# Two transformer layers on eight cores: softmax, taps, last expert pair and turn of the routing weights rearranged

## The chip, the cores and the metric

The kernel runs on the 8 cores of one Trainium2 chip. Each core takes one of the 8 batch entries (128 tokens of width 128); the cores exchange nothing. The time is that of the device in microseconds, of the slowest core. Lower is better.

## The reference

```python
x = x + tanh(g_xattn[0]) * L0_xattn(ctx, ctx, layernorm(x), mask, W_merge, b_merge)
x = x + tanh(g_ffn[0])   * L0_ffn(layernorm(x))
x = x + tanh(g_xattn[1]) * L1_xattn(layernorm(x), ctx, W_q, b_q, W_k, b_k, W_v, b_v)
x = x + tanh(g_ffn[1])   * L1_ffn(x)
```

- L0_xattn: scores of layernorm(x) against the 77 context rows, scaled by 1/sqrt(128), masked entries at -1e9, softmax, product with the context, product with W_merge, plus b_merge.
- L0_ffn: a depthwise convolution with 3 taps over tokens and a pointwise 128x128 product, silu, added to the input; a router with 8 experts of which the best 2 are taken (softmax over the two); every expert is silu(x W_e + b_e); the weighted sum goes through out_w and is added; root-mean-square norm; a feed-forward part of width 32 with gelu.
- L1_xattn: ordinary cross attention with 77 context rows.
- L1_ffn: 64 experts of width 64 (relu squared), sigmoid router with a correction bias, best 4 of 8 groups and best 8 experts, weights normalised and scaled by 2.5; a shared expert of width 256.

## The kernel before

The program is written engine by engine, and each engine's instructions run in the order in which they stand in its block. Engines meet only through named semaphores: `signal(..., name)` counts one up, `wait(engine, name)` stops everything queued behind it on that engine. There is no planner; the order is by hand.

Tokens lie on the 128 partitions, or features do where a tile's name ends in `_T`. All products are in float32; one matmul of the program shows as two PE instructions in the trace (and two weight loads), a transposition (`turn`, L608) as one. `keep_warm` (L616) issues products of ones whose result nobody reads.

Stages, in order of time:

- First softmax (DVE L456 to 471, ACT L364 to 366). PE makes `ksum` and `scores`. DVE takes the layernorm's mean out (`offset`), makes `masked` with its row maximum `top_score` in one operation (L460), then `shifted = (masked - top_score) * rstd` (L463), where `rstd` comes from POOL (L297). ACT scales the merge weight (`merge_raw`, L363) ahead of the exponential (L366), whose row sum goes to PSUM; DVE inverts it (L470) and scales (`att_n`, L471).
- Layer-0 attention out: `x1_ps` and its transpose; DVE copies the latter (`x1_T`, L481). PE then has the `KT` product (L646), the router's bias as a one-row product into `logits0_ps` (L648), and the three tap products (L653).
- Taps: ACT scales tap 2 (L382), DVE taps 1 and 0 (L485) and then `u` (L487), the layernormed x1. PE turns the three taps into `pw_ps` (L661) and `u` into `uT_ps` (L663), then makes the expert bias products, one row each, at rows 0, 32, 64 and 96 (L668). ACT makes the silu `s_T` (L385), DVE adds (`y_T`, L491).
- Layer-0 experts: router product (L671), four products of two experts each into `ez_ps` (L674), ACT silus `es` in SBUF (L394 to 398), DVE weights the first three pairs (L511), and the last pair is weighted by PE with diagonal matrices (L687).
- Feed-forward, layer-1 attention, then the layer-1 experts (L749 to 765): `raise_group(n)` makes group n of hidden activations (group 0 is the shared expert, the others are 8 experts wide, four 128-column blocks), ACT and POOL make relu and its square, DVE weights them with `c_T` into `hid` (L589), `lower(n)` multiplies by the down weights. Five banks hold raised groups in rotation. Behind group `TURN_AFTER` PE turns the routing weights `c_twice`, behind group `SHARED_AFTER` it makes the shared expert's down product, and `lower` runs `LOWER_BEHIND` groups behind.

Of the kernel before, what the change touches and what calls it, by code (L numbers as in the profile page):

```python
# [8 lines left out]
ALU = mybir.AluOpType  # L9
# [3 lines left out]
P = 128  # L13
# [4 lines left out]
PAD = -3.0e38  # L18
# [25 lines left out]
def flamingo_core(nc, core_in, head_in, kv_in, ffn_in, row_in, b_merge_in, expert_b, ffu_in, expert_T, up_w, down_w, out):  # L44
# [23 lines left out]
    TURN_AFTER, SHARED_AFTER, LOWER_BEHIND = 4, 5, 7  # L68
# [14 lines left out]
    with ExitStack() as ctx:  # L83
        def sb(name, shape, dt=F32):
            return ctx.enter_context(nc.sbuf_tensor(name, shape, dt))
# [47 lines left out]
        shifted = sb("shifted", [P, LK])  # L133
# [74 lines left out]
        ez_ps = [bank[4 + n][:, 0:PAIR] for n in range(PAIRS)]  # L208
        comb_ps, out_ffd_ps, hp_ps, ffd_ps, geluT_ps = (bank[2][:, 0:P], bank[3][:, 2 * P:2 * P + HID + 1], bank[3][:, 0:D + 1],
                                                        bank[4][:, 0:HID + 1], bank[5][0:HID, 0:P])  # L210
        V_ps, spare_ps, spare_high_ps = bank[6][0:LK, 0:D], bank[7][:, 0:2 * P], bank[0][:, 2 * P:]
# [6 lines left out]
        def sem(name):  # L218
# [19 lines left out]
            "ksum_done scores_done scores_read ln0_stats ln0_mean ln0_var ln0_rstd shifted_ready att_exp att_ready KT_done V_done KT_copied V_copied "  # L238
            "V_centred G_done G_copied x1_done WK_done WK_copied bqK_copied bias_ready conv_bias_ready "
            "ln1_ssq ln1_rstd x1T_done x1T_copied tap0_done tap1_done tap2_done u_ready tap0_scaled tap1_scaled tap2_scaled uT_done pw_done silu_ready y_ready yb_ready logits0_done "  # L240
            "mid_ready tanh_ready rw_ready diag_ready ez0_done ez1_done ez2_done ez3_done es0_ready es1_ready es2_ready es3_ready es4_ready "
# [17 lines left out]
        def wait(eng, name, value=1):  # L259
            eng.wait_ge(once[name], value)  # L260

        def signal(instruction, name):
            return instruction.then_inc(once[name], 1)
# [81 lines left out]
        def _(act):  # L345
# [18 lines left out]
            wait(act, "shifted_ready")  # L364
            wait(act, "scores_read")
            signal(a.activation(att[:], shifted[:], ACT.Exp, accum_out=total_ps), "att_exp")  # L366
# [15 lines left out]
            signal(a.activation(taps[:, KD - 1, :], tap_ps[KD - 1], ACT.Copy, scale=rstd[:, 1:2]), "tap2_scaled")  # L382
            wait(act, "pw_done")
# [11 lines left out]
            n = PAIRS - 1  # L395
            wait(act, f"ez{n}_done")
            signal(a.activation(es[:, 2 * n, :], ez_ps[n][:, 0:D], ACT.Silu), "es3_ready")
            signal(a.activation(es[:, 2 * n + 1, :], ez_ps[n][:, D:], ACT.Silu), "es4_ready")
# [28 lines left out]
        def _(dve):  # L427
# [32 lines left out]
            signal(v.tensor_tensor_reduce(masked[:], scores_ps, offset[:], 1.0, PAD, ALU.subtract, ALU.max, top_score[:]), "scores_read")  # L460
            wait(dve, "scores_read")
            wait(dve, "ln0_rstd")
            signal(v.tensor_scalar(shifted[:], masked[:], top_score[:], rstd[:, 0:1], ALU.subtract, ALU.mult), "shifted_ready")  # L463
# [22 lines left out]
            wait(dve, "x1_done")  # L486
            signal(v.tensor_scalar(u[:], x1_ps[:, 0:D], rstd[:, 1:2], None, ALU.mult), "u_ready")  # L487
# [112 lines left out]
        def _(pe):  # L600
# [15 lines left out]
            def keep_warm(n, dst=spare_ps, start=True):  # L616

                for _ in range(n):
                    mm(dst, bf16_ones[:, 0:P], bf16_ones, start=start, stop=True, skip_group_check=True)  # L619

            keep_warm(12)
# [24 lines left out]
            pe.wait_ge(row_loaded, 16)  # L647
            product(logits0_ps, ones_pp[0:1, :], row[0:1, R["r0b"]], stop=False)  # L648
# [3 lines left out]
            for k in (2, 1, 0):  # L652
                product(tap_ps[k], x1_T[:], pwk[:, k, :], f"tap{k}_done", start=k != 1)  # L653
# [12 lines left out]
            for n in range(PAIRS):  # L666
                at = slice(32 * n, 32 * n + 1)
                product(ez_ps[n], ones_pp[at, :], eb[at, :], stop=False)  # L668

# [3 lines left out]
            for n in range(PAIRS):  # L673
                product(ez_ps[n], y_T[:], expT[:, n * PAIR:(n + 1) * PAIR], f"ez{n}_done", start=False)  # L674
            wait(pe, "ffd_ready", 2)
            wait(pe, "silu_ready")
            product(out_ffd_ps, ffn[:, F["outw"]], ffd_n[:], "out_ffd_done")
            keep_warm(2, spare_high_ps, start=False)
# [153 lines left out]
```

## Time and profile before

| | us |
|---|---|
| median of 3 runs | 43.54 (43.48 to 43.56) |
| the profiled execution | 43.62 |
| its span, slowest core (4) | 41.8 |
| the other cores | 41.3 to 41.5 |
| PE busy | 37.0 (88%), 277 instructions |
| DVE, ACT, POOL busy | 23.1, 22.4, 12.5 |
| chain that ended last | PE 64%, DVE 11%, DMA 9%, ACT 3%, POOL 3%, issue 3% |

The span runs from the first to the last instruction of a core; what the time has beyond it lies before and after. PE is matrix multiplication, PEld its weight loads, which overlap with it. Ends of matmuls are modelled: products that follow each other without a gap overlap in the table, so their pitch (the distance of their starts) tells the cost, not their duration. The chain is followed back from the last instruction, at each step to what released it.

### The profile page before, as it was taken

Reading aid. Unit: us, or ns where it says so; the run is one execution under the profiler, and the core shown is the slowest. Engines: PE = TensorE matmul, PEld = TensorE weight load, DVE = VectorE, ACT = ScalarE, POOL = GpSimd, SP = SyncE. Lnnn points to the kernel's source line nnn. Section 1 sums busy time; section 2 is a strip of 40 time slices with the busy share of each in tenths; the row PEclk is TensorE's granted clock in tenths of the full one; section 3 lists DMA queues with packets and bytes.
Section 4 is the critical chain, followed back from the end, with each engine's and each line's share of the span. In section 5 each row is a group of like instructions: output and inputs, shape, how many; then the busy total and the mean of one; then the engine's idle time right before and its main releaser. Section 6 shows DMA issues by size and latency. Waiting matters only on the chain.

```text
span 41.8 us, 829 instructions; the slowest of 8 cores (41.3 to 41.8 us)
## 1 busy us (share of the span) xinstructions
PE 37.0 (88%) x277; PEld 31.6 (76%) x277; DVE 23.1 (55%) x89; ACT 22.4 (54%) x53; POOL 12.5 (30%) x36
## 2 busy tenths in 40 slices
PE   2999926999999999999999999969999999999600
PEld 2669706897599789456848999959999999999400
DVE  2118658118478915595455449988999996000210
ACT  3906198551449961625997388997489790000000
POOL 3803889055506200501400474654450000000000
PEclk9999999999999999999999999999999999999999
DMA  0293799989999999899872000000000000000001
GB/s 0 76 234 28 177 284 285 318 246 291 286 318 341 263 312 412 306 383 315 316 333 91 33 8 0 0 0 0 0 16 0 0 0 0 0 0 0 0 5 57
DMA packets 1788, 6.00 MB, mean 143 GB/s; under 512 B 209, under 2 KB 1016, under 8 KB 1656
## 3 DMA queue, kind: packets, MB, share of 16 engines
q1 hardware_dynamic: 1584, 5.86, 46.5%
q10 hardware_dynamic: 200, 0.09, 0.8%
q8 instruction: 2, 0.03, 0.3%
q14 instruction: 2, 0.02, 0.1%
HBM read 5.88 MB, written 0.07 MB: 142 GB/s over the span
## 4 chain that ended last, share of the span: by engine, by line
PE 64%; DVE 11%; DMA 9%; issue 3%; ACT 3%; POOL 3%; SPq 1%; DVEq 0%
PE bank L604 24%; PE bank L745 17%; DMA head<-head_in 9%; PE bank L738 9%; PE bank L610 8%; PE bank L619 6%; POOL rstd L297 3%; ACT squares L374 2%; DVE allowed L569 2%; DVE gbest L564 2%; SPq L270 1%; DVE x_out L597 1%; ACT sg L416 1%; DVE c_twice L573 1%; DVE emr L572 1%
## 5 line engine op out<-in xcount | busy, mean ns | idle before, releaser
L619 PE MATMUL bank<-const-bfloat16-1.0 128*128 128x256 bf16 x44 | 8.3, 324 | 0.8 <-PEq L824 0.8
L738 PE MATMUL bank<-x3c_T,up_sb 128*128 128x128 f32 x68 | 8.3, 276 | 0.0
L738 PEld LDWEIGHTS bank<-x3c_T,up_sb 128*128 128x128 f32 x68 | 7.9, 192 | 0.0
L745 PE MATMUL bank<-down_sb,hid 128*128 128x128 f32 x64 | 7.5, 275 | 0.0
L745 PEld LDWEIGHTS bank<-down_sb,hid 128*128 128x128 f32 x64 | 7.3, 192 | 0.0
L619 PEld LDWEIGHTS bank<-const-bfloat16-1.0 128*128 128x128 bf16 x44 | 5.1, 124 | 2.1 <-issue 0.9
L589 DVE TENSOR_TENSOR hid<-sq,c_T 128x512 f32<-128x512 f32 x8 | 5.8, 777 | 0.1
L421 ACT ACTIVATE relu<-bank 128x512 f32<-128x512 f32 (+1 forms) x9 | 5.1, 567 | 1.4 <-PE bank L738 1.3
L297 POOL TENSOR_TENSOR rstd<-ssq,neg_half 128x1 f32<-128x1 f32 x4 | 2.2, 559 | 9.9 <-ACT squares L374 9.9
L342 POOL TENSOR_TENSOR sq<-relu 128x512 f32<-128x512 f32 x3 | 3.2, 1054 | 2.5 <-ACT relu L421 2.5
L424 ACT ACTIVATE sq<-relu 128x512 f32<-128x512 f32 (+1 forms) x6 | 3.6, 594 | 0.2
L597 DVE SCALAR_TENSOR_TENSOR x_out<-bank,esum,x3s 128x128 f32<-128x128 f32 x1 | 0.4, 352 | 4.3 <-PE bank L745 4.3
L374 ACT ACTIVATE squares<-bank 128x129 f32<-128x129 f32 x4 | 1.1, 279 | 2.6 <-PE bank L604 2.6
L604 PE MATMUL bank<-expT,y_T 128*128 128x256 f32 x8 | 2.0, 389 | 0.0
L319 POOL TENSOR_SCALAR pwk<-head 128x128 f32<-128x128 f32 x3 | 1.8, 630 | 0.3 <-DMA head<-head_in 0.3
L348 ACT ACT_TABLE_LOAD x1 | 1.3, 1283 | 0.7 <-PEq L824 0.7
L604 PEld LDWEIGHTS bank<-expT,y_T 128*128 128x128 f32 x8 | 1.4, 190 | 0.2
L511 DVE TENSOR_TENSOR esw<-es,rw 128x256 f32<-128x256 f32 x3 | 1.5, 558 | 0.1
L330 POOL TENSOR_TENSOR diag<-ident,rw 128x256 f32<-128x256 f32 x1 | 0.9, 890 | 1.9 <-DVE rw L506 1.9
L604 PE MATMUL bank<-gated_merge,att_n 128*77 128x130 f32 x2 | 0.4, 290 | 1.2 <-DVE att_n L471 1.2
L408 ACT ACT_TABLE_LOAD x1 | 1.3, 1283 | 0.0
L411 ACT ACT_TABLE_LOAD x1 | 1.3, 1283 | 0.0
(197 smaller groups left out, 62.9 us busy)
## 6 DMA issues: line engine op xcount, KB each, us to landing
down_sb<-down_w SPq DMA_DIRECT2D x1, 2176.0 KB, 18.8
up_sb<-up_w SPq DMA_DIRECT2D x2, 768.0 KB, 11.9
up_sb<-up_w SPq DMA_DIRECT2D x1, 640.0 KB, 9.1
expT<-expert_T SPq DMA_DIRECT2D x1, 512.0 KB, 5.9
ffn<-ffn_in SPq DMA_DIRECT2D x1, 289.0 KB, 6.5
kvw<-kv_in SPq DMA_DIRECT2D x1, 193.0 KB, 5.0
head<-head_in SPq DMA_DIRECT2D x1, 128.0 KB, 3.9
core<-core_in SPq DMA_DIRECT2D x1, 112.5 KB, 2.1
```

Source lines behind the costliest of these rows:

```text
L297: signal(g.tensor_tensor(rstd[:, n:n + 1], var, neg_half[:], ALU.pow), rstd_name)
L319: g.tensor_scalar(pwk[:, k, :], head[:, H["pw_T"]], head[:, H["dwk"].start + k:H["dwk"].start + k + 1], None, ALU.mult).then_inc(once["pwk ...
L342: g.tensor_tensor(sq[:, cols], relu[:, cols], relu[:, cols], ALU.mult).then_inc(squared_pool, 1)
L374: signal(a.activation(squares[:, n, :], src, ACT.Square, scale=scale, accum_out=ssq[:, n:n + 1]), name)
L421: a.activation(relu[:, cols], z_bank[n % Z_BANKS][:, 0:cols.stop - cols.start], ACT.Relu).then_inc(relu_done, 1)
L424: a.activation(sq[:, cols], relu[:, cols], ACT.Square).then_inc(squared_act, 1)
L589: v.tensor_tensor(hid[:, (n - 1) * GW:n * GW].rearrange("p (j t) -> p j t", t=P), sq[:, group_slice(n)].rearrange("p (j t) -> p j t", t=P) ...
L604: last = mm(dst, a_, b_, start=start, stop=stop, skip_group_check=True)
L610: last = mm(dst, src, ident[0:src.shape[0], 0:src.shape[0]], start=start, stop=stop, is_transpose=True, skip_group_check=True)
L619: mm(dst, bf16_ones[:, 0:P], bf16_ones, start=start, stop=True, skip_group_check=True)
L738: last = mm(dst, up_sb[:, at:at + P], x3c_T[:], start=True, stop=True)
L745: last = mm(routed_ps, hid[:, at:at + P], down_sb[:, SH + at:SH + at + P], start=n == 1 and j == 0, stop=n == GROUPS and j == JB - 1)
```

## The change

The maximum of the first softmax is taken of scores already scaled by `rstd`, and the exponential subtracts it as a bias (`neg_top`), so that the operation `shifted` goes. The router's bias product moves behind the expert biases, and the product of tap 1 opens its bank itself. `u` is made by ACT, behind tap 2. The last expert pair is two products of 128 columns in two banks, each with its own semaphore, bias product and silu; the silus go to SBUF as before. The warm-up products at this place write to another bank and wait for `mid_ready`; the first row of warm-up products has 11 instead of 12. The routing weights are turned behind group 5 instead of group 4. The part left out of the diff renames semaphores (`neg_top_ready` for `shifted_ready`) and adds `ez4_done`.

```diff
@@ -65,7 +65,7 @@
     BM = CTX_ROWS - 1
     WEIGHTED_PAIRS = PAIRS - 1
 
-    TURN_AFTER, SHARED_AFTER, LOWER_BEHIND = 4, 5, 7
+    TURN_AFTER, SHARED_AFTER, LOWER_BEHIND = 5, 5, 7
 
     EPS_AT, MEAN_AT, DX = D, D + 1, D + 2
     assert SH <= GW and 2 * E1 == P and E0 * D == 2 * GW
@@ -130,7 +130,7 @@
         offset = sb("offset", [P, LK])
         masked = sb("masked", [P, LK])
         top_score = sb("top_score", [P, 1])
-        shifted = sb("shifted", [P, LK])
+        neg_top = sb("neg_top", [P, 1])
         att = sb("att", [P, LK])
         inv_total = sb("inv_total", [P, 1])
         att_n = sb("att_n", [P, LK])
@@ -205,10 +205,11 @@
         G_ps, bias_ps, KT_ps = bank[4][0:LK, 0:DX], bank[5][:, 0:1], bank[6][:, 0:LK]
         tap_ps, pw_ps = [bank[7][:, 0:D], bank[2][:, 0:D], bank[3][:, 0:D]], bank[3][:, D:2 * D]
         WK_ps, bqK_ps, logits0_ps = bank[1][:, 2 * P:2 * P + LK], bank[1][:, 3 * P:3 * P + LK], bank[2][:, 3 * P:3 * P + E0]
-        ez_ps = [bank[4 + n][:, 0:PAIR] for n in range(PAIRS)]
+        ez_ps = [bank[4 + n][:, 0:PAIR] for n in range(PAIRS - 1)]
+        last_ez_ps = [bank[7][:, 0:D], bank[0][:, 2 * P:3 * P]]
         comb_ps, out_ffd_ps, hp_ps, ffd_ps, geluT_ps = (bank[2][:, 0:P], bank[3][:, 2 * P:2 * P + HID + 1], bank[3][:, 0:D + 1],
                                                         bank[4][:, 0:HID + 1], bank[5][0:HID, 0:P])
-        V_ps, spare_ps, spare_high_ps = bank[6][0:LK, 0:D], bank[7][:, 0:2 * P], bank[0][:, 2 * P:]
+        V_ps, spare_ps, spare_high_ps = bank[6][0:LK, 0:D], bank[7][:, 0:2 * P], bank[2][:, P:3 * P]
         scores2_ps, total2_ps, PT_ps = bank[2][:, 0:LK], bank[2][:, 511:512], bank[3][0:LK, 0:P]
         x3cT_ps, x3c_ps, logits1_ps = bank[1][:, 0:P], bank[3][:, 0:DX], bank[4][:, 0:E1]
         cT_ps, shared_ps, routed_ps = bank[2][:, 0:P], bank[3][:, 0:D], bank[4][:, 0:D]
...
@@ -361,9 +362,8 @@
             signal(a.activation(b_gated[BM:BM + 1, :], b_row[BM:BM + 1, :], ACT.Copy, scale=b_gate, accum_out=b_sum[BM:BM + 1, :]), "b_row_scaled")
             act.wait_ge(head_loaded, 16)
             signal(a.activation(merge_raw[:], head[:, H["merge_T"]], ACT.Copy, scale=tg[:, 0:1], accum_out=merge_sum[:]), "merge_scaled")
-            wait(act, "shifted_ready")
-            wait(act, "scores_read")
-            signal(a.activation(att[:], shifted[:], ACT.Exp, accum_out=total_ps), "att_exp")
+            wait(act, "neg_top_ready")
+            signal(a.activation(att[:], masked[:], ACT.Exp, bias=neg_top[:], accum_out=total_ps), "att_exp")
             a.preload_act_table_set("silu_and_others")
             act.wait_ge(conv_loaded, 16)
             wait(act, "bias_ready")
@@ -380,6 +380,7 @@
             wait(act, "tap2_done")
             wait(act, "ln1_rstd")
             signal(a.activation(taps[:, KD - 1, :], tap_ps[KD - 1], ACT.Copy, scale=rstd[:, 1:2]), "tap2_scaled")
+            signal(a.activation(u[:], x1_ps[:, 0:D], ACT.Copy, scale=rstd[:, 1:2]), "u_ready")
             wait(act, "pw_done")
             wait(act, "conv_bias_ready")
             signal(a.activation(s_T[:], pw_ps, ACT.Silu, bias=conv_bias[:]), "silu_ready")
@@ -392,10 +393,9 @@
             for n in range(PAIRS - 1):
                 wait(act, f"ez{n}_done")
                 signal(a.activation(es[:, 2 * n:2 * n + 2, :].rearrange("p a b -> p (a b)"), ez_ps[n], ACT.Silu), f"es{n}_ready")
-            n = PAIRS - 1
-            wait(act, f"ez{n}_done")
-            signal(a.activation(es[:, 2 * n, :], ez_ps[n][:, 0:D], ACT.Silu), "es3_ready")
-            signal(a.activation(es[:, 2 * n + 1, :], ez_ps[n][:, D:], ACT.Silu), "es4_ready")
+            for n in range(2):
+                wait(act, f"ez{3 + n}_done")
+                signal(a.activation(es[:, E0 - 2 + n, :], last_ez_ps[n], ACT.Silu), f"es{3 + n}_ready")
             a.preload_act_table_set("gelu_and_others")
             wait(act, "hp_done")
             square_sum(2, hp_ps, SCALE, "rms_ssq")
@@ -457,10 +457,10 @@
             own()
             link(v.scalar_tensor_tensor(offset[:], ksum_ps, mv[:, 0:1], mask_add[:], ALU.mult, ALU.subtract))
             wait(dve, "scores_done")
-            signal(v.tensor_tensor_reduce(masked[:], scores_ps, offset[:], 1.0, PAD, ALU.subtract, ALU.max, top_score[:]), "scores_read")
+            wait(dve, "ln0_rstd")
+            signal(v.tensor_tensor_reduce(masked[:], scores_ps, offset[:], rstd[:, 0:1], PAD, ALU.subtract, ALU.max, top_score[:]), "scores_read")
             wait(dve, "scores_read")
-            wait(dve, "ln0_rstd")
-            signal(v.tensor_scalar(shifted[:], masked[:], top_score[:], rstd[:, 0:1], ALU.subtract, ALU.mult), "shifted_ready")
+            signal(v.tensor_scalar(neg_top[:], top_score[:], -1.0, None, ALU.mult), "neg_top_ready")
             v.tensor_copy(xb[:, MEAN_AT:], mv[:, 0:1]).then_inc(once["xb_ready"], 1)
 
             wait(dve, "merge_scaled")
@@ -483,8 +483,6 @@
             for k in (1, 0):
                 wait(dve, f"tap{k}_done")
                 signal(v.tensor_scalar(taps[:, k, :], tap_ps[k], rstd[:, 1:2], None, ALU.mult), f"tap{k}_scaled")
-            wait(dve, "x1_done")
-            signal(v.tensor_scalar(u[:], x1_ps[:, 0:D], rstd[:, 1:2], None, ALU.mult), "u_ready")
 
             wait(dve, "uT_done")
             wait(dve, "silu_ready")
@@ -619,7 +617,7 @@
                     mm(dst, bf16_ones[:, 0:P], bf16_ones, start=start, stop=True, skip_group_check=True)
 
 
-            keep_warm(12)
+            keep_warm(11)
             wait(pe, "ones_ready")
             pe.wait_ge(core_loaded, 16)
             product(ksum_ps, ones_pp[:], ctx_T, "ksum_done")
@@ -644,13 +642,11 @@
             product(x1T_ps, G[:, 0:D], ctx_tok, "x1T_done", start=False)
             pe.wait_ge(kv_loaded, 16)
             product(KT_ps, kvw[:, KV["wk"]], ctx_T, "KT_done")
-            pe.wait_ge(row_loaded, 16)
-            product(logits0_ps, ones_pp[0:1, :], row[0:1, R["r0b"]], stop=False)
 
             wait(pe, "pwk_ready", KD)
             wait(pe, "x1T_copied")
             for k in (2, 1, 0):
-                product(tap_ps[k], x1_T[:], pwk[:, k, :], f"tap{k}_done", start=k != 1)
+                product(tap_ps[k], x1_T[:], pwk[:, k, :], f"tap{k}_done")
             wait(pe, "KT_copied")
             product(WK_ps, kvw[:, KV["wq_T"]], KT[:], start=False)
             product(bqK_ps, kvw[:, KV["bq"]].broadcast_to([P, P]), KT[:], "WK_done", start=False)
@@ -663,18 +659,27 @@
             turn(uT_ps, u[:], "uT_done", start=False)
             pe.wait_ge(eb_loaded, 16)
             wait(pe, "conv_bias_ready")
-            for n in range(PAIRS):
+            for n in range(PAIRS - 1):
                 at = slice(32 * n, 32 * n + 1)
                 product(ez_ps[n], ones_pp[at, :], eb[at, :], stop=False)
+            at = slice(32 * (PAIRS - 1), 32 * (PAIRS - 1) + 1)
+            product(last_ez_ps[0], ones_pp[at, :], eb[at, 0:D], stop=False)
+            product(last_ez_ps[1], ones_pp[at, :], eb[at, D:], start=False, stop=False)
+            pe.wait_ge(row_loaded, 16)
+            product(logits0_ps, ones_pp[0:1, :], row[0:1, R["r0b"]], start=False, stop=False)
 
             wait(pe, "y_ready")
             product(logits0_ps, y_T[:], head[:, H["r0_T"]], "logits0_done", start=False)
             pe.wait_ge(exp_loaded, 16)
-            for n in range(PAIRS):
+            for n in range(PAIRS - 1):
                 product(ez_ps[n], y_T[:], expT[:, n * PAIR:(n + 1) * PAIR], f"ez{n}_done", start=False)
+            for n in range(2):
+                e = E0 - 2 + n
+                product(last_ez_ps[n], y_T[:], expT[:, e * D:(e + 1) * D], f"ez{3 + n}_done", start=False)
             wait(pe, "ffd_ready", 2)
             wait(pe, "silu_ready")
             product(out_ffd_ps, ffn[:, F["outw"]], ffd_n[:], "out_ffd_done")
+            wait(pe, "mid_ready")
             keep_warm(2, spare_high_ps, start=False)
             for n in range(WEIGHTED_PAIRS):
                 wait(pe, f"weighted{n}")
```

## Rows read from the trace of the kernel before

**Rows 1.** The cores of the run: core, span, mean granted TensorE clock.

```profile
core 1: 41.4 us, clock 1.000
core 4: 41.8 us, clock 1.000
```

**Rows 2.** Timeline of core 4, PE: start, us, engine line op, tiles, count [idle before].

```profile
27.08 0.50 PE L738 MATMUL bank<-x3c_T,up_sb 128*128 128x128 f32 x3
27.89 0.33 PE L610 MATMUL bank<-ident,c_twice 128*128 128x128 f32 x1 [0.31 <-DVE c_twice L573]
28.05 1.06 PE L738 MATMUL bank<-x3c_T,up_sb 128*128 128x128 f32 x8
28.95 0.28 PE L604 MATMUL bank<-down_sb,sq 128*128 128x128 f32 x1
```

**Rows 3.** Timeline of core 4, DVE, at the same place.

```profile
28.78 0.29 DVE L584 COPY c_T<-bank 128x128 f32<-128x128 f32 x1
29.11 0.69 DVE L589 TENSOR_TENSOR hid<-sq,c_T 128x512 f32<-128x512 f32 x1
```

**Rows 4.** Timeline of core 4, DVE and ACT, first softmax.

```profile
4.40 0.24 DVE L460 CUSTOM_DVE_ANT_0 masked<-bank,offset 128x77 f32<-128x77 f32 x1 [0.24 <-PE bank L604]
...
4.68 0.42 DVE L463 TENSOR_SCALAR shifted<-masked,top_score,rstd 128x77 f32<-128x77 f32 x1
...
5.12 0.40 ACT L363 ACTIVATE merge_raw<-head,tg 128x128 f32<-128x128 f32 x1 [1.19 <-DMA head<-head_in]
...
5.52 0.25 ACT L366 ACTIVATE att<-shifted 128x77 f32<-128x77 f32 x1
...
5.67 0.15 ACT L366 ACTIVATION_READ_ACCUMULATOR att<-shifted 128x1 f32 x1
...
6.04 0.16 DVE L470 RECIPROCAL inv_total<-bank 128x1 f32<-128x1 f32 x1
```

**Rows 5.** Timeline of core 1, POOL, DVE and ACT, first softmax.

```profile
4.16 0.57 POOL L297 TENSOR_TENSOR rstd<-var_eps,neg_half 128x1 f32<-128x1 f32 x1 [2.15 <-DVE var_eps L454]
...
4.84 0.32 DVE L463 TENSOR_SCALAR shifted<-masked,top_score,rstd 128x77 f32<-128x77 f32 x1
...
5.19 0.27 ACT L366 ACTIVATE att<-shifted 128x77 f32<-128x77 f32 x1 [0.58 <-DVE shifted L463]
```

**Rows 6.** Timeline of core 4, from the copy of x1_T to the taps.

```profile
8.25 0.29 DVE L481 COPY x_T<-bank 128x128 f32<-128x128 f32 x1 [0.86 <-PE bank L604]
...
8.32 0.29 PEld L604 LDWEIGHTS bank<-row,ones_pp 1*128 1x128 f32 x2
...
8.43 0.33 ACT L379 ACTIVATE KT<-bank,kvw 128x77 f32<-128x77 f32 x1
...
8.66 0.19 PEld L604 LDWEIGHTS bank<-pwk,x_T 128*128 128x128 f32 x1
```

**Rows 7.** Timeline of core 4, DVE, taps to y_T.

```profile
9.48 0.61 DVE L485 TENSOR_SCALAR taps<-bank,rstd 128x128 f32<-128x128 f32 x2 [0.94 <-PE bank L604]
10.01 0.34 DVE L487 TENSOR_SCALAR u<-bank,rstd 128x128 f32<-128x128 f32 x1
10.98 0.29 DVE L491 TENSOR_TENSOR y_T<-bank,s_T 128x128 f32<-128x128 f32 x1 [0.63 <-ACT s_T L385]
```

**Rows 8.** Timeline of core 4, weight loads and products of the biases and the router.

```profile
10.66 0.31 PEld L604 LDWEIGHTS bank<-eb,ones_pp 1*128 1x128 f32 x8
...
10.66 0.71 PE L604 MATMUL bank<-eb,ones_pp 1*128 1x256 f32 x8
...
11.32 0.19 PEld L604 LDWEIGHTS bank<-head,y_T 128*128 128x128 f32 x1 [0.35 <-DVE y_T L491]
```

**Rows 9.** Timeline of core 4, the last silu and the last weightings.

```profile
13.29 1.17 DVE L511 TENSOR_TENSOR esw<-es,rw 128x256 f32<-128x256 f32 x2
...
13.75 0.27 ACT L398 ACTIVATE es<-bank 128x128 f32<-128x128 f32 x1
```

**Rows 10.** Timeline of core 4, PE, first warm-up products.

```profile
0.76 2.72 PE L619 MATMUL bank<-const-bfloat16-1.0 128*128 128x256 bf16 x12 [0.76 <-PEq L824]
```

More of the change, by code:

```diff
@@ L237, in flamingo_core @@
             "xb_ready pwk_ready ffd_ready g_norm_ready ffu_mean g_ffu_ready "
-            "ksum_done scores_done scores_read ln0_stats ln0_mean ln0_var ln0_rstd shifted_ready att_exp att_ready KT_done V_done KT_copied V_copied "
+            "ksum_done scores_done scores_read ln0_stats ln0_mean ln0_var ln0_rstd neg_top_ready att_exp att_ready KT_done V_done KT_copied V_copied "
             "V_centred G_done G_copied x1_done WK_done WK_copied bqK_copied bias_ready conv_bias_ready "
             "ln1_ssq ln1_rstd x1T_done x1T_copied tap0_done tap1_done tap2_done u_ready tap0_scaled tap1_scaled tap2_scaled uT_done pw_done silu_ready y_ready yb_ready logits0_done "
-            "mid_ready tanh_ready rw_ready diag_ready ez0_done ez1_done ez2_done ez3_done es0_ready es1_ready es2_ready es3_ready es4_ready "
+            "mid_ready tanh_ready rw_ready diag_ready ez0_done ez1_done ez2_done ez3_done ez4_done es0_ready es1_ready es2_ready es3_ready es4_ready "
             "weighted0 weighted1 weighted2 comb_done "
```

## The prediction

> **What bounds the kernel now.** I read the profile from the end. The spans of the cores come first: core 4 needs 41.8 us, core 1 and its like 41.4 us [rows 1]. So one core sets the time, and a gain counts only if core 4 has it. The chain of waits of core 4 then shows three stretches. Up to 6.6 us it follows a transfer: the first half of `head` comes late, ScalarE starts `merge_raw` (L363) only at 5.12 us and the exponential at 5.52 [rows 4]. From there to 23 us it alternates between short PE products and the small DVE, ACT and POOL steps between them. From 23 us on it is the expert layer, where PE runs without a pause, except for one place: the last up product before the turn of the routing weights starts at 27.30 us (the row of three ends at 27.58, and one product lasts 0.28), and the turn starts at 27.89, because it waits for `c_twice` [rows 2]. After that PE is back to back to the end. What is taken from PE's queue there, or from its hole, is taken from the end.
>
> **1. The turn behind group 5 instead of group 4 (`TURN_AFTER` 4 to 5).** Eight PE instructions (the four 128-column blocks of group 5, two each) move ahead of the wait. Their pitch is (28.95 - 28.05) / 8 = 0.112 us [rows 2]. Before: the last product of group 4 starts at 27.30, the first shared down product at 28.95, so 1.65 us. After: 9 pitches to the turn (1.01 us, so 28.31, when `c_twice`, ready for the turn at 27.89, has long been there), one more to the shared product: 28.42. The gain is 0.53 us. The row shows only 0.31 us of idle time before the turn; the rest is the drain and the refill of the array (0.28 - 0.11 of the last product's tail, and 0.16 instead of 0.11 from the turn to the next product), which disappear as well. What could be late next: `c_T`. The turn now ends at 28.31 + 0.33 = 28.64, and the copy started at 28.78 even before, since DVE had its own sums to do first [rows 3]; it is not later. The first weighting then ends at 29.80 as before [rows 3], and the first `lower` starts at 28.42 + 20 x 0.112 = 30.66: 0.86 us to spare, and PE takes 0.9 us for each further group. Queued behind the waiting turn are the shared product and all of the rest, and now less time is spent in that wait. Group 5 needs the bank of group 0, whose relu is four groups earlier in PE's order. Sum: -0.53 us; bounds -0.31 (only the idle time) and -0.59 (everything from the end of the last product's pitch to the turn, 0.47, and both pitches of refill).
>
> **2. Softmax.** `masked` is now scaled by `rstd` and so waits for it; the subtraction of 128x77 goes, a negation of 128x1 comes, and the exponential gets a bias operand. On core 4: `masked` to the next dependent DVE step is 4.68 - 4.40 = 0.28 us [rows 4]. With the negation at about 0.2 us the bias is there by 5.1 us, while ScalarE is held by `merge_raw` until 5.52 [rows 4]. The exponential itself grows: a 128x77 activation with a bias from memory took 0.33 us (`KT`, [rows 6]), this one without took 0.25 [rows 4], so 0.08 more. Its sum was ready at 5.67 + 0.15 = 5.82 and is now ready at 5.90, but the reciprocal starts only at 6.04 [rows 4], behind `merge_raw`'s own chain. So on core 4: 0, with 0.14 us to spare. On the other cores it is a loss: on core 1 `rstd` ends at 4.73, the subtraction starts at 4.84 and the exponential at 5.19, 0.46 us after `rstd` [rows 5]. After the change: 0.11 + 0.28 + 0.19 = 0.58, and 0.08 in the exponential: +0.20 us. These cores are 0.4 us shorter than core 4 [rows 1], so this stays below the maximum by about 0.2 us. One `keep_warm` fewer at the front moves the score products earlier by one pitch; `masked` waits for `rstd` anyway: 0.
>
> **3. The router's bias product moved.** It sat between the `KT` product and the taps. `x1_T` is copied at 8.25 + 0.29 = 8.54, yet the first weight load of the taps starts at 8.66, right behind the bias's one-row loads [rows 6]. Where a load waits only for an engine it starts 0.05 us after it (y_T ends at 10.98 + 0.29 = 11.27, the load at 11.32, [rows 7, 8]). So the taps start at 8.59 or 8.60: -0.065 us, and with them the scaled taps, the silu and `y_T`, since POOL's `rstd` is earlier than the first tap. Bounds: 0 (if `rstd` binds) and -0.12.
>
> **4. `u` on ScalarE.** On DVE it ran 10.01 to 10.35, behind the taps (9.48 to 10.09), and its turn came after that; `y_T` starts at 10.98 and had waited for the silu, not for the turn [rows 7]. ScalarE has nothing in its queue between its own tap and the silu; the silu is queued behind `u` there, and it waits for the last tap's turn, which can't start before DVE is done at 10.09. 0 by itself. But the turn of `u` can now follow the last tap's turn directly: DVE's 0.26 us from 10.09 to 10.35 go from PE's queue, less one pitch of 0.11 for that tap's turn. What lies behind it, the bias products, starts 0.15 us earlier relative to `y_T`.
>
> **5. The last pair split, and the bias products.** The eight bias instructions last from 10.66 to 11.37, and the router's weight load starts at 11.32, where `y_T` also arrives [rows 8]: PE has nothing to spare. Added there are four one-row passes of 128 columns in place of two of 256, which share a row group and so can't overlap, and two passes of 8 columns. Two 8-column passes cost 8.66 - 8.32 = 0.34 us alone, with the change back to full rows [rows 6], which the stretch has anyway. I take two extra pitches of 0.11 less the 0.15 us from point 4 less what overlaps: between 0 and +0.07, say +0.02; bounds 0 and +0.34 (a full further round). The expert products themselves stream as many columns as before. The silus of the last experts end at 14.02 and could end 0.15 earlier; DVE's weighting ends at 14.46 [rows 9], and PE takes those first: 0. `keep_warm(2)` behind `mid_ready`: that value feeds the tanh on which the weighting itself rests, and PE gets there only behind all the expert products; queued behind it are the turns of the weighted pairs, which are held by DVE: 0.
>
> *A rule beside this.* The eight one-row loads start within 0.31 us of busy time [rows 8], so four row groups work side by side. The Trainium skill, TensorEngine Tiling (Array Packing), Key Properties, says that tiles load and multiply in parallel and that a change of mode drains the array; by it the two router passes would be hidden under the expert ones and point 5 would be 0, with one drain saved in point 3. Its section Instruction Overhead gives about 60 cycles for any small matmul, which as an estimate at 2.4 GHz would be 0.05 us for the two. The trace agrees with the parallel loads.
>
> **The sum.** The profiled execution: 43.62 us, of which 41.8 is core 4's span and 1.8 lies around it. 43.62 - 0.53 - 0.065 + 0.02 = 43.05. The median shown is 43.54, 0.08 below the profiled execution, so 42.97.
>
> **Rivals.** (A) *The bias group holds the router.* If the second half of the last pair and the router's bias each open a further round of about 0.3 us [rows 8], `logits0` comes 0.2 to 0.3 later: 43.15 to 43.3. For it: PE has no room there. Against: row groups overlap. 0.13. (B) *Only the idle time counts*, because products after the turn wait for hid or for a bank: 43.2. Against it is 0.86 us of room. 0.06. (C) *Softmax decides*, on the cores whose `head` is in time: 41.4 + 0.20 - 0.58 + 1.8 = 42.8 if no core is late, up to 43.1 if the scaled DVE operation is 0.2 dearer. 0.06. (D) *Slower: PE's clock.* The first 12 warm-up products take 0.21 us each (2.72 us for all, with a tail) [rows 10], the pace of 1.2 GHz for 256 columns, and the expert layer's pace of 0.112 us is that of 2.4 GHz. Core 4 reaches the faster pace within the second set of warm-up products. One fewer of them makes the busy stretch 0.21 us shorter. Should the clock not rise there, the next stretch is run at half pace: the 14 PE instructions from the first tap load at 8.66 [rows 6] to the biases at 10.66 [rows 8] (six for taps, four for the two products with `KT`, four turns) would each cost 0.11 more, 1.5 us, of which the steps of DVE hide perhaps half; so 43.8 or more. It decides only on a core where the rise comes in the last 0.2 us of the warm-up. 0.03. The Trainium skill, TensorE: Matmul & The Clock Gate, Part 1, says that the slow state is the default and that activity releases it; by it the removed product works against the change. (E) The change leaves the end where it is, by waits not named here: 43.5. 0.02.
>
> **How the numbers follow.** Forecast 0.70, at 42.97, its own range 42.85 to 43.08. With (A) to (C) on both sides the range of 8 in 10 is 42.80 to 43.18. Faster by over 0.2% (about what a measurement of this kernel can tell from no change), that is below 43.45: 0.70 + 0.13 + 0.06 + 0.06 = 0.95. Within 0.2%: 0.02. Slower: 0.03 from (D).
>
> **What would show it.** Right: in the profile of the changed kernel the turn has no idle time before it, and from the last product of group 4 to the first shared product it is 1.12 us and not 1.65; the hid operations start where they did and PE doesn't wait for them; the tap products start 0.05 us behind the copy of `x1_T`; the load of the router's weights comes 0.05 us behind `y_T`; cores with an early `head` start their exponential 0.58 us after `rstd`. Wrong: idle time of PE ahead of a `lower`, a router load more than 0.1 us behind `y_T`, tap scalings that now wait for POOL, or a slowest core whose `merge_raw` is early.

## The result and the profile after

The changed kernel takes 48.88 us (median, 48.74 to 48.93), the kernel before 43.51 us in the same comparison (43.48 to 43.56). The ratio is 1.123 (95% interval 1.120 to 1.126): slower by 12%, where 42.97 us had been forecast.

The cores of the profiled execution of the changed kernel, as in [rows 1]: core, span, mean granted clock.

```profile
core 0: 41.3 us, clock 1.000
core 1: 41.1 us, clock 1.000
core 2: 41.1 us, clock 1.000
core 3: 47.1 us, clock 1.000
core 4: 41.1 us, clock 1.000
core 5: 44.0 us, clock 1.000
core 6: 41.2 us, clock 1.000
core 7: 41.0 us, clock 1.000
```

Six cores are about 0.3 us shorter than those of before. Two are longer, one by 2.9 us and one by 6.0, and the kernel's time is that of the longest. The other three executions are alike: their long cores have 46.9 and 43.9; 46.9, 47.1 and 43.7; 47.1, 43.6 and 43.7 us. They are not the same cores each time. So nothing in the work itself became 12% dearer: some cores lose something by chance, and each of these executions has at least one that does. I call such a core late. Without them the execution would take about 43.1 us, an estimate from the longest of the other cores (41.3) and the 1.8 us that lie around a span.
The pitch of the products shows it. Timeline of PE in the changed kernel, core 3, from the first product on real data:

```profile
3.18 0.68 PE L602 MATMUL bank<-core,ones_pp 128*128 128x77 f32 x2
3.65 0.63 PE L602 MATMUL bank<-core 128*128 128x77 f32 x2
4.08 1.91 PE L617 MATMUL bank<-const-bfloat16-1.0 128*128 128x256 bf16 x8
6.53 0.69 PE L602 MATMUL bank<-gated_merge,att_n 128*77 128x130 f32 x2 [0.54 <-DVE att_n L471]
...
9.65 1.62 PE L602 MATMUL bank<-pwk,x_T 128*128 128x128 f32 x6
...
14.64 3.76 PE L602 MATMUL bank<-expT,y_T 128*128 128x256 f32 x10
...
20.18 0.62 PE L608 MATMUL bank<-ident,esw 128*128 128x128 f32 x2
20.60 0.30 PE L617 MATMUL bank<-const-bfloat16-1.0 128*128 128x256 bf16 x1
```

The same stretch of core 1, which is in time:

```profile
8.51 0.91 PE L602 MATMUL bank<-pwk,x_T 128*128 128x128 f32 x6 [0.29 <-DVE x_T L481]
...
11.39 1.99 PE L602 MATMUL bank<-expT,y_T 128*128 128x256 f32 x10
...
14.60 0.27 PE L617 MATMUL bank<-const-bfloat16-1.0 128*128 128x256 bf16 x1
```

Six tap instructions last 1.62 us on core 3 and 0.91 on core 1, and the ten expert instructions 3.76 us against 1.99. That is 1.2 GHz instead of 2.4. On core 3 the last product at the slow pace lies ahead of 20.6 us: the warm-up product at 20.60 lasts 0.30, the ones before it 0.42. Core 1 issues the same product at 14.60, so core 3 is 6.0 us behind there, and that is the whole of the difference between the two spans. On core 5 the pace rises near 13.4 us, in the expert bias products. All cores start at the slow pace; in this execution those in time reach the fast one between 4.1 and 6.5 us, most of them while PE works through its second set of warm-up products. On core 3 the profile shows PE busy without a pause from 10 to 20 us before the rise comes; waiting for data isn't what holds it.

Where the idle places lie ahead of that shows best on core 5, the front of whose queue is this:

```profile
2.64 0.63 PE L617 MATMUL bank<-const-bfloat16-1.0 128*128 128x256 bf16 x2
3.48 0.68 PE L602 MATMUL bank<-core,ones_pp 128*128 128x77 f32 x2 [0.21 <-DMA core<-core_in]
3.95 0.63 PE L602 MATMUL bank<-core 128*128 128x77 f32 x2
4.38 1.91 PE L617 MATMUL bank<-const-bfloat16-1.0 128*128 128x256 bf16 x8
7.10 0.69 PE L602 MATMUL bank<-gated_merge,att_n 128*77 128x130 f32 x2 [0.81 <-DVE att_n L471]
```

There are two: 0.21 us ahead of the first real product, where the eleven warm-up products have run out and `core` hasn't landed, and 0.81 us ahead of the first attention product. Before, twelve products at a pitch of 0.21 ([rows 10]) reached up to the first real one without a hole, here on core 4:

```profile
3.28 0.55 PE L604 MATMUL bank<-core,ones_pp 128*128 128x77 f32 x2
```

The idle places don't tell which core will be late. Core 2 of the changed kernel, which is in time, has the queue of core 3 to within 0.02 us up to its first attention product:

```profile
4.07 1.91 PE L617 MATMUL bank<-const-bfloat16-1.0 128*128 128x256 bf16 x8
6.51 0.42 PE L602 MATMUL bank<-gated_merge,att_n 128*77 128x130 f32 x2 [0.54 <-DVE att_n L471]
```

It runs its warm-up products at the slow pace too, waits the same 0.54 us, and then has the fast pace (0.42 where core 3 has 0.69). Core 0, also in time, shows 0.19 us of idle time ahead of its first real product, and core 3, which is late, shows none there. So whatever the idle places do, they can only change the chance of a late core.

### The profile page after: what moved, and what is told of

The parts are those of the page before. It is cut to its first block, busy times and chain, and to the rows that moved or that the text cites. A ratio compares the mean times of both kernels' runs of the same rounds, so it can differ in the third digit from the quotient of the medians.

```text
span 47.1 us, 833 instructions; the slowest of 8 cores (41.0 to 47.1 us)
## 1 busy us (share of the span) xinstructions
PE 43.1 (91%) x280; PEld 37.4 (79%) x280; DVE 22.5 (48%) x88; ACT 23.1 (49%) x54; POOL 12.4 (26%) x36
## 3 DMA queue, kind: packets, MB, share of 16 engines
q1 hardware_dynamic: 1584, 5.86, 41.5%
## 4 chain that ended last, share of the span: by engine, by line
PE 78%; DMA 5%; DVE 5%; POOL 2%; issue 2%; ACT 2%; DVEq 0%; POOLq 0%
PE bank L602 32%; PE bank L743 16%; PE bank L750 15%; PE bank L608 8%; PE bank L617 6%; DMA core<-core_in 5%; POOL rstd L298 2%; ACT att L366 1%; ACT squares L374 1%; DVE x_out L595 1%; DVE att_n L471 1%; DVE masked L461 1%; DVE bn L448 1%; DVE gelu_in L525 1%; DVE inv_total L470 0%
## 5 line engine op out<-in xcount | busy, mean ns | idle before, releaser
L617 PE MATMUL bank<-const-bfloat16-1.0 128*128 128x256 bf16 x43 | 9.2, 352 | 0.8 <-PEq L829 0.8
L298 POOL TENSOR_TENSOR rstd<-ssq,neg_half 128x1 f32<-128x1 f32 x4 | 2.2, 558 | 13.4 <-ACT squares L374 13.4
L602 PE MATMUL bank<-expT,y_T 128*128 128x256 f32 (+1 forms) x10 | 3.8, 563 | 0.0
L602 PEld LDWEIGHTS bank<-expT,y_T 128*128 128x128 f32 x10 | 3.0, 335 | 0.5
L608 PE MATMUL bank<-ident,esw 128*128 128x128 f32 x6 | 1.9, 415 | 0.0
L602 PE MATMUL bank<-pwk,x_T 128*128 128x128 f32 x6 | 1.6, 443 | 0.1
L395 ACT ACTIVATE es<-bank 128x256 f32<-128x256 f32 x3 | 1.2, 385 | 1.2 <-PE bank L602 1.2
```

The lines of the kernel that those rows point to most:

```text
L298: signal(g.tensor_tensor(rstd[:, n:n + 1], var, neg_half[:], ALU.pow), rstd_name)
L602: last = mm(dst, a_, b_, start=start, stop=stop, skip_group_check=True)
L608: last = mm(dst, src, ident[0:src.shape[0], 0:src.shape[0]], start=start, stop=stop, is_transpose=True, skip_group_check=True)
```

## What the rest of the change did

Cores in time show the terms of the sum, with nothing of the clock in them. PE at the turn, core 1 of the kernel before:

```profile
26.54 0.61 PE L738 MATMUL bank<-x3c_T,up_sb 128*128 128x128 f32 x4
27.46 0.33 PE L610 MATMUL bank<-ident,c_twice 128*128 128x128 f32 x1 [0.32 <-DVE c_twice L573]
27.63 1.07 PE L738 MATMUL bank<-x3c_T,up_sb 128*128 128x128 f32 x8
28.53 0.61 PE L604 MATMUL bank<-down_sb,sq 128*128 128x128 f32 x4
```

and of the changed kernel:

```profile
26.61 1.61 PE L743 MATMUL bank<-x3c_T,up_sb 128*128 128x128 f32 x13
28.06 0.27 PE L608 MATMUL bank<-ident,c_twice 128*128 128x128 f32 x1
28.17 0.61 PE L602 MATMUL bank<-down_sb,sq 128*128 128x128 f32 x4
```

The wait and the refill are gone. From the last product of group 4 (the last of the four at 26.54, three pitches of 0.11 on, so 26.87) to the first shared one it was 28.53 - 26.87 = 1.66 us. It is now the ten pitches that were forecast, 1.12 us (28.17 - 27.05, where the last product of group 4 is nine pitches ahead of the turn). That is -0.54 us, against the -0.53 of the forecast.

Softmax on core 1 of the changed kernel, POOL, DVE and ACT; before it is [rows 5]:

```profile
4.11 0.57 POOL L298 TENSOR_TENSOR rstd<-var_eps,neg_half 128x1 f32<-128x1 f32 x1 [2.10 <-DVE var_eps L454]
...
4.86 0.30 DVE L461 CUSTOM_DVE_ANT_0 masked<-bank,offset,rstd 128x77 f32<-128x77 f32 x1 [0.67 <-POOL rstd L298]
...
5.20 0.15 DVE L463 TENSOR_SCALAR neg_top<-top_score 128x1 f32<-128x1 f32 x1
...
5.39 0.36 ACT L366 ACTIVATE att<-masked,neg_top 128x77 f32<-128x77 f32 x1 [0.76 <-DVE neg_top L463]
```

The exponential starts 0.71 us after `rstd` (5.39 - 4.68), where it was 0.46 and 0.58 had been forecast. The scaled operation starts 0.18 behind `rstd` and not 0.11, and takes 0.34 to the next dependent step and not 0.28: with a scale from memory the operation lasts 0.30 us on all eight cores, and 0.24 on all eight before. The exponential lasts 0.09 more (0.36 against 0.27), where 0.08 had been forecast. Together about +0.3 us, not +0.2, on every core whose `head` is in time.

The taps, core 1 of the changed kernel:

```profile
8.07 0.29 DVE L481 COPY x_T<-bank 128x128 f32<-128x128 f32 x1 [0.87 <-PE bank L602]
...
8.48 0.30 PEld L602 LDWEIGHTS bank<-pwk,x_T 128*128 128x128 f32 x2 [0.41 <-issue]
```

The load starts 0.12 us after the copy's end (8.36), as it did before (8.25 + 0.29 = 8.54 to 8.66, [rows 6]). The router's bias products had not held it. The hole of 0.41 us ahead of it now stands empty. From the start of this copy to the start of `y_T` it is 2.73 us in both kernels (7.81 to 10.54 on core 1 before, 8.07 to 10.80 now), so `u` on ScalarE cost and gained nothing on that way.

The biases and the router, same core, DVE first:

```profile
10.80 0.29 DVE L489 TENSOR_TENSOR y_T<-bank,s_T 128x128 f32<-128x128 f32 x1 [0.89 <-ACT s_T L386]
...
10.87 0.28 PE L602 MATMUL bank<-row,ones_pp 1*128 1x8 f32 x2
11.14 0.39 PE L602 MATMUL bank<-head,y_T 128*128 128x8 f32 x2
```

The router's load and product still start 0.05 us behind `y_T` (10.80 + 0.29 = 11.09), as in [rows 7, 8]: the longer bias group costs 0, against +0.02. It had room: its first product comes 0.47 us ahead of `y_T` (10.33), where on core 1 before it was 0.32 (10.22 and 10.54), the 0.15 us that point 4 of the prediction had given it.

So a core in time had -0.54 + 0.3 + 0, and its span went from 41.4 to 41.1 us. Followed along core 1, the softmax's loss is 0.26 us at the copy of `x1_T` (7.81 to 8.07) and 0.18 at `c_twice` (27.12 to 27.30); with the turn's -0.54 that makes -0.36, which is what the two spans differ by before rounding. What gave 0.08 us back in between stays open.

## The experiments

The experiments ran on two chips, the first four beside the kernel before on one, the last four on the other. Beside each time I give the median span of the undisturbed cores (full clock in the expert layer, not late), and how many of all cores were late, by more than 1.5 us beyond that span. Every late core had kept the full clock (a mean of 0.996 or more), and no core with the lower clock had a span over 44.2 us. Late cores come in two groups, near +2.8 and near +5.9 us, with one between. The kernel before had 2 late cores of 144 in these comparisons, both of the smaller group, and an undisturbed core of it took 41.4 to 41.5 us.

**The twelfth warm-up product back in the changed kernel.**

```diff
-            keep_warm(11)
+            keep_warm(12)
             wait(pe, "ones_ready")
```

> The changed kernel with the twelfth warm-up product back, nothing else. In the changed kernel's profile core 3 gets TensorE's faster level only in the expert part and core 5 after the expert silus' biases, while the other six cores need 41.0 to 41.3 us. Theory W (the missing warm-up product alone lets some cores miss the rise): no core misses it any more, all spans about 41.1 to 41.3, time 42.9 to 43.1. Theory G (the longer idle time of PE between the last warm-up product and the first attention product, 0.25 us of it from softmax and 0.21 from the missing product, lets them miss it): some cores still miss it, but fewer, time 43 to 49 from run to run. Theory N (neither; something later in the queue): 48.9 as in the changed kernel.

45.16 us (44.93 to 45.56) beside 45.47 for the kernel before; undisturbed cores 41.2. Late: 1 of 40 (by 2.6 us), against 10 of 32 in the changed kernel's first comparison. One product of 0.21 us takes nearly all of the loss away; that it isn't the other chip that does so, the last four experiments show. Theory N falls. W forecast no late core, G a few.

**Eleven products in the kernel before.**

```diff
-            keep_warm(12)
+            keep_warm(11)
```

> The kernel before with 11 instead of 12 warm-up products at the front, nothing else. Theory W: one or two cores of eight miss the rise in nearly every execution, time near 49.4 (43.5 plus the 5.9 us that core 3 lost). Theory G: the idle time before the first attention product grows by 0.21 only; rare misses, time mostly 43.3 to 43.5. Theory N: 43.5 always.

45.84 us (45.42 to 46.17), ratio 1.005 (0.975 to 1.035), which decides nothing. Late: 2 of 32, at 44.2 and 44.4 us. None by 5.9. So the missing product alone isn't W's 49 us. Whether it makes late cores more frequent in the old queue, 2 of 32 against 2 of 144 is too little to tell.

**The new softmax alone, 12 products.**

```diff
...
+            wait(dve, "ln0_rstd")
-            signal(v.tensor_tensor_reduce(masked[:], scores_ps, offset[:], 1.0, PAD, ...), "scores_read")
+            signal(v.tensor_tensor_reduce(masked[:], scores_ps, offset[:], rstd[:, 0:1], PAD, ...), "scores_read")
...
-            signal(v.tensor_scalar(shifted[:], masked[:], top_score[:], rstd[:, 0:1], ...), "shifted_ready")
+            signal(v.tensor_scalar(neg_top[:], top_score[:], -1.0, None, ALU.mult), "neg_top_ready")
```

> The kernel before with the new softmax alone (scaled maximum, bias in the exponential), 12 warm-up products. Theory W: no core misses the rise; the cores whose head comes early are 0.28 us longer (41.7), the slowest stays at 41.8, time 43.5 to 43.7. Theory G: idle time grows by 0.28, the most of any part, so some cores miss it, time up to 49. Theory N: as W.

46.31 us (46.19 to 46.47), ratio to before 1.016 (1.004 to 1.029); undisturbed cores 41.7, 0.2 to 0.3 longer than before. Late: 9 of 40, every one by 2.6 to 3.0 us. W fails here, since no product is missing. Core 1 of it, which is late, with the front of its queue and the place where the pace rises:

```profile
2.64 0.84 PE L618 MATMUL bank<-const-bfloat16-1.0 128*128 128x256 bf16 x3
3.28 0.59 PE L603 MATMUL bank<-core,ones_pp 128*128 128x77 f32 x2
...
4.09 1.91 PE L618 MATMUL bank<-const-bfloat16-1.0 128*128 128x256 bf16 x8
6.55 0.69 PE L603 MATMUL bank<-gated_merge,att_n 128*77 128x130 f32 x2 [0.55 <-DVE att_n L470]
...
12.83 0.42 PE L609 MATMUL bank<-ident,u 128*128 128x128 f32 x1
13.18 0.84 PE L603 MATMUL bank<-eb,ones_pp 1*128 1x256 f32 x8
13.95 0.39 PE L603 MATMUL bank<-head,y_T 128*128 128x8 f32 x2
```

There is no hole ahead of 3.28 here, but still 0.55 us ahead of 6.55; the pace has risen by 13.95 (the router's product takes 0.39 us, as on core 1 of the changed kernel, and not 0.60 as on its core 3).

**The old softmax in the changed kernel, 11 products.**

```diff
...
-            signal(v.tensor_scalar(neg_top[:], top_score[:], -1.0, None, ALU.mult), "neg_top_ready")
+            wait(dve, "ln0_rstd")
+            signal(v.tensor_scalar(shifted[:], masked[:], top_score[:], rstd[:, 0:1], ...), "shifted_ready")
...
```

> The changed kernel with the softmax of before and still 11 warm-up products. Theory W: misses remain, time near 48.6. Theory G: the idle time is 0.28 shorter than in the changed kernel, misses become rarer, time 42.8 to 48.6; the undisturbed cores need 40.8 us. Theory N: 48.6.

46.88 us, from 44.77 to 48.52: the spread itself is the finding. Late: 5 of 32, two by 2.7 and three by 5.6 to 5.8 us. Undisturbed cores 40.9. So with the narrow idle place of before and only the hole at the front, cores are late too, by the large amount among them. 5 of 32 is clearly more than the 0 of 64 of the same queue and softmax with twelve products (below, on the other chip), but can't be told from the 2 of 32 of the old queue with eleven. The front of the queue of core 4, 46.7 us:

```profile
2.63 0.63 PE L618 MATMUL bank<-const-bfloat16-1.0 128*128 128x256 bf16 x2
3.27 0.68 PE L603 MATMUL bank<-core,ones_pp 128*128 128x77 f32 x2
...
4.18 1.91 PE L618 MATMUL bank<-const-bfloat16-1.0 128*128 128x256 bf16 x8
6.22 0.69 PE L603 MATMUL bank<-gated_merge,att_n 128*77 128x130 f32 x2
```

The last of the eleven starts at 2.85 and the next product at 3.27, a distance of 0.42 instead of 0.21; ahead of 6.22 the profile shows no idle time at all. Core 6 of the same execution, late by 5.6 us, starts that product at 3.13, so its hole is under 0.1 us; core 2, in time, starts it at 3.39.

**The changed kernel again, beside the next three.**

> The changed kernel unchanged, beside the next three on one chip. The runs so far give three groups of cores: in time, about 2.8 us longer (TensorE's faster level comes near 13.4 us), about 5.9 us longer (near 20.3 us). Theory of two losses (the missing warm-up product leaves PE idle before the first real product, and the longer softmax widens the idle time before the first attention product; each takes a chance to rise from some cores): again 2 or more of 8 cores late per execution, with some of the 5.9 us group, time near 48.7. Theory of a chance result of the first chip: late cores rare, time near that of before.

48.91 us (48.78 to 48.97), ratio 1.067 (1.057 to 1.077) to a kernel before of 45.59. Late: 15 of 48, of which eleven by 5.9 to 6.1, one by 4.3 and three by 2.4 to 2.7. The result is not that of one chip. That the absolute time is the same as in the first comparison, while the kernel before is 2 us slower here, has a simple reason: in both the time is set by late cores, and these kept the full clock.

Two late cores of one execution, core 3 (47.2 us) and core 4 (43.8), issue the same products within 0.01 us of each other from 6.64 on; ahead of that core 4 had begun its first real product 0.16 us earlier. First core 3, then core 4:

```profile
12.92 1.24 PE L602 MATMUL bank<-eb,ones_pp 1*128 1x256 f32 x10
...
12.92 0.92 PE L602 MATMUL bank<-eb,ones_pp 1*128 1x256 f32 x10
```

The pace rises near 13.4 us on core 4 and near 20.7 on core 3. Nothing in PE's queue tells them apart there.

**Twelve and ten warm-up products in the changed kernel.**

```diff
-            keep_warm(11)
+            keep_warm(12)
...
-            keep_warm(8)
+            keep_warm(10)
```

> The changed kernel with 12 warm-up products at the front and 10 instead of 8 behind the score products, so that PE is at work until the first attention product is nearly ready. Theory of two losses: no core is late, undisturbed cores at 41.1 to 41.4 (up to 0.2 of it for a warm-up product still running on cores at the slower level), time about 43.0 on a chip that grants the full clock. If only the front product mattered: the same as with 12 and 8, where 1 of 40 cores was late. If the gap doesn't matter at all and late cores come by chance: as many late cores as in the changed kernel.

45.16 us (45.02 to 45.35), ratio 0.985 (0.957 to 1.012). Late: 0 of 56; undisturbed 41.1. It does no better in time than 12 and 8 (45.16 there, in another comparison), and 0 of 56 can't be told from 1 of 40. So it doesn't show whether the second idle place matters once the twelfth product is there.

**The old softmax and twelve products in the changed kernel.**

> The changed kernel with the softmax of before and 12 warm-up products: what is left of the change is the turn, u, the taps' order, the split pair. Theory of two losses: no late core (both idle times are those of before), undisturbed cores at 40.8 to 40.9, which is 0.53 below before, time 0.5 us below before. If something else in the changed queue were the cause: late cores as in the changed kernel.

44.92 us (44.79 to 45.35), ratio 0.980 (0.968 to 0.992): faster than before, by 1 to 3%. Late: 0 of 64; undisturbed 40.9. This is the changed kernel without its two costs, and the lowest median of its comparison.

**The turn behind group 5 in the kernel before, nothing else.**

```diff
-    TURN_AFTER, SHARED_AFTER, LOWER_BEHIND = 4, 5, 7
+    TURN_AFTER, SHARED_AFTER, LOWER_BEHIND = 5, 5, 7
```

> The kernel before with the turn behind group 5 and nothing else. The sum of the prediction gives -0.53 us on every core: undisturbed cores at 40.8 to 40.9. The rival that counts only the idle time gives -0.31: 41.1. If the rest of the changed kernel (taps, u, split pair) is worth nothing, this one and the changed kernel with the old softmax and 12 products are equal within 0.1 us.

45.33 us (44.91 to 45.58), ratio 0.989 (0.965 to 1.014). Undisturbed cores 40.9, so -0.5 to -0.6 us by this line alone, and equal to the previous experiment's. The rival that counts only the idle time (41.1) falls; taps, `u` and split pair are worth nothing within 0.1 us. PE at the turn, core 2:

```profile
26.24 1.73 PE L738 MATMUL bank<-x3c_T,up_sb 128*128 128x128 f32 x14
27.80 0.27 PE L610 MATMUL bank<-ident,c_twice 128*128 128x128 f32 x1
27.91 0.61 PE L604 MATMUL bank<-down_sb,sq 128*128 128x128 f32 x4
```

Late: 3 of 48, each by about 2.9 us, and most of the time's spread of 0.7 us comes from them: the three executions with one took 45.54 to 45.58, the others 44.91 to 45.12. The kernel before isn't free of this either; it only meets it rarely.

## What the runs show together

| warm-up products, softmax, rest of the queue | late cores |
|---|---|
| 12, old, before (kernel before) | 2 of 144 |
| 12, old, before with the turn moved | 3 of 48 |
| 11, old, before | 2 of 32 |
| 12, new, before | 9 of 40 |
| 12, old, changed | 0 of 64 |
| 12, new, changed (8 or 10 behind the scores) | 1 of 96 |
| 11, old, changed | 5 of 32 |
| 11, new, changed (the changed kernel) | 25 of 80 |

Shown: in the changed queue the twelfth product decides (1 of 160 late with it, 30 of 112 without). On the second chip of the experiments alone it is 0 of 120 against 15 of 48, on the first 1 of 40 against 5 of 32. Shown: it is TensorE's pace, not work, in which a late core loses its time. Shown: the loss of 5.9 us came only with 11 products in the changed queue (19 of its 30 late cores, none of the 17 others). Shown: the softmax adds late cores in the old queue with 12 products (9 of 40 against 1 of 56 of the kernel before beside it, and 5 of 192 in all). Not shown: that it adds any in the changed queue (25 of 80 against 5 of 32 with 11 products can't be told apart), and what 11 products do in the old queue with the new softmax, which wasn't run.

Argued, and not shown: that the product counts because it fills the idle place ahead of the first real product. Each core's own idle places don't predict whether it is late, and no run put anything else into that place.

Open: the new softmax with 12 products gave 9 of 40 in the old queue and 1 of 40 in the changed one, in one comparison on one chip, though up to 7 us PE has the same products in both. The timelines give no reason. Open too: why the late cores of the old queue rise near 13.4 us, and 19 of the 30 of the changed queue lose 5.6 us or more, which in the profiles is a rise past 20 us. The changed queue has a longer group of one-row products about 13.4 us (ten and two in place of eight), which would fit; it wasn't tried apart, and cores 3 and 4 above, which have this group at the same time, rise at different ones.

## Why the prediction was wrong, point by point

- **Point 1, the turn: right.** -0.53 forecast, -0.54 measured, and `c_T` was not later relative to the rest (on core 1 its copy starts 1.24 us behind the start of `c_twice` in both kernels, 28.36 - 27.12 and 28.54 - 27.30). The idle time in the profile's row (0.31) would have given little more than half.
- **Point 2, softmax: mis-sized, and its cover was luck.** The direction was right, the size 0.2 against 0.3 us: the scaled maximum, not the exponential, was mis-sized (0.18 and 0.34 against 0.11 and 0.28). It was to be hidden behind core 4, whose `head` came late; in the changed kernel's profile no core has that (`merge_raw` starts at 4.01 us on core 4 and at 4.62 at the latest), so the late `head` was a matter of one execution.
- **Point 2, last sentence, is the step that failed.** "One `keep_warm` fewer at the front moves the score products earlier by one pitch; `masked` waits for `rstd` anyway: 0." It priced the product by the queue alone, at 0. The runs showed in its place that without it 30 of 112 cores of the changed queue were late, by 2.4 to 6.1 us, and with it 1 of 160. What it fills is the time up to the landing of `core` (the first real product starts at 3.18 and 3.48 us on the two late cores); that this is why it counts is argued only. Rival (D) held that the clock could miss its rise, but got 0.03, on the argument that only a core whose rise comes in the last 0.2 us of the warm-up could miss it. Cores 2 and 3 ran alike, warm-up and all, up to 6.5 us, and one of them missed it. Its price was wrong as well: 43.8 or more, since I let the slow pace end with the bias products; it lasted to 20.6 us on core 3, and the time was 48.88.
- **The chance was taken for one core, the time is that of eight.** 25 of 80 cores were late, and all ten executions had at least one. The prediction's own first sentence says that the slowest core sets the time.
- **Point 3, the taps: 0 and not -0.065.** The load's distance to the copy was 0.12 us with and without the product ahead of it. I took 0.05 from the router's load, which stands behind another wait.
- **Points 4 and 5: right**, 0 and 0 against 0 and +0.02, and the 0.15 us of room came as forecast.
- The signs of a wrong forecast listed at the end were four. One of them came, a slowest core whose `merge_raw` is early (4.13 us on core 3), but for a reason that none of them named, the pace of the products at 6 us.

The Trainium skill's sentence on the clock (TensorE: Matmul & The Clock Gate, Part 1: the slow state is the default, activity releases it) is borne out in its first half by all traces here: every core starts at the pace of 1.2 GHz. The second half they bear out only loosely: core 3 was busy without a pause from 10 to 20 us at the slow pace, and got the fast one at 20.6.

## What to carry to other kernels

A warm-up product that looks like surplus may be what keeps TensorE's clock from missing its rise; before one is removed, read at which microsecond the pace rises, on every core and over several executions, since two cores with the same timeline can differ in it. A gain that holds on each core is worth nothing if the change gives each core a chance to lose more: the time is that of the slowest of eight. And a mean clock of 1.000 doesn't say that the first microseconds were fast; the pitch of equal products does.

## What was not expected of the hardware

- A core that misses the rise stays at half pace although PE then is busy nearly without a pause: core 3 from 7 to 20.6 us. Its rise came 16 us after that of core 1, near 4 us.
- Two cores with nearly the same products at the same times can get the fast pace 14 us apart (cores 2 and 3 of the changed kernel) or 7 us apart (cores 4 and 3 of its second comparison).
- The loss comes in steps (2.4 to 3.0 and 5.6 to 6.1 us, one of 4.3 between), not in a spread.
- A DVE reduction of 128x77 with a scale from memory took 0.30 us against 0.24, and began 0.18 us after the POOL result that it waits for, where the subtraction began 0.11 after it.
- Four more one-row passes in the bias group cost the router's product nothing, with 0.15 us more room ahead of `y_T`.
